# Order of the last projection units and the first attention steps in a fused attention and FFN kernel

**Profiler page.** How to read it: one execution, slowest core, us unless ns; L and a number is a source line. 1 busy time by engine, 2 the same in 40 slices (tenths; PEclk the granted TensorE clock), 3 DMA queues, 4 the chain that set the end, 5 groups by cost and what they waited for, 6 DMA issues and landing times.

```text
span 832.3 us, 17327 instructions; the slowest of 8 cores (822.5 to 832.3 us)
## 1 busy us (share of the span) xinstructions
PE 748.4 (90%) x5728; PEld 366.4 (44%) x5808; DVE 580.7 (70%) x789; ACT 581.5 (70%) x804; POOL 422.8 (51%) x281
## 2 busy tenths in 40 slices
PE   0799899999836878798899999999999999999997
PEld 0344455555524445453344444444444444444443
DVE  2467766676646978866879796775876867868732
ACT  2499999999936555547999787776777676677700
POOL 1074867667875666836756454444443444444400
PEclk9999999999966989899999999999999999999999
DMA  9993453443495799668981144252352442623493
GB/s 178 179 207 76 90 126 103 106 102 64 74 186 86 201 231 219 188 215 211 165 166 50 54 131 126 74 177 77 101 154 76 127 127 76 178 78 101 129 304 124
DMA packets 75384, 113.06 MB, mean 136 GB/s; under 512 B 7296, under 2 KB 54400, under 8 KB 75040
## 3 DMA queue, kind: packets, MB, share of 16 engines
q1 hardware_dynamic: 58816, 84.53, 33.2%
q0 software_dynamic: 14032, 25.23, 20.8%
q10 hardware_dynamic: 2448, 2.19, 0.8%
HBM read 116.15 MB, written 29.39 MB: 175 GB/s over the span
## 4 chain that ended last, share of the span: by engine, by line
PE 47%; DMA 4%; SPq 1%; issue 1%; ACT 1%; POOL 0%; DVE 0%; ACTq 0%; DVEq 0%; POOLq 0%
PE PA L324 12%; PE PT L324 12%; PE PB L1052 12%; PE PA L1052 11%; DMA w1t<-w 2%; DMA w2big<-w2b 2%; SPq L1037 1%; SPq L1031 0%; ACT ix L1161 0%; ACT ghi L1179 0%; ACT L1161 0%; POOL ghi L1200 0%; ACT att L348 0%; POOL att L357 0%; ACT glo L1176 0%
## 5 line engine op out<-in xcount | busy, mean ns | idle before, releaser
L1200 POOL TENSOR_TENSOR ghi<-ghi,glo 128x512 f32<-128x512 f32 x128 | 187.4, 1464 | 217.6 <-ACT ghi L1179 217.4
L324 PE MATMUL PT<-xnT,w1t 128*128 128x512 bf16 x499 | 119.6, 379 | 2.6 <-PEq L414 2.0
L324 PE MATMUL PA<-xnT,w1t 128*128 128x512 bf16 x504 | 119.7, 379 | 1.9 <-DMA w1t<-w 1.2
L481 POOL TENSOR_TENSOR sv<-sv,bmean 128x1024 f32<-128x1024 f32 (+1 forms) x32 | 62.4, 1967 | 87.0 <-DVE bvar L581 87.0
L1098 DVE SCALAR_TENSOR_TENSOR ghi<-hm,ghi 128x512 f32<-128x512 int32 x128 | 105.8, 826 | 0.4 <-POOL ghi L1200 0.4
L1102 DVE SCALAR_TENSOR_TENSOR yq<-glo,ghi 128x512 int32<-128x512 f32 x128 | 100.1, 782 | 0.2
L1176 ACT ACTIVATE glo<-ix,cg 128x512 f32<-128x512 bf16 x128 | 90.9, 711 | 0.3
L1179 ACT ACTIVATE ghi<-ix,cg 128x512 f32<-128x512 bf16 x128 | 90.9, 710 | 0.0
L324 PEld LDWEIGHTS PT<-xnT,w1t 128*128 128x128 bf16 x512 | 50.0, 98 | 62.1 <-issue 1.8
L1140 DVE SCALAR_TENSOR_TENSOR hm<-PT,b1s,ix 128x512 int32<-128x512 f32 x64 | 48.1, 751 | 41.5 <-ACT ix L1161 37.7
L324 PEld LDWEIGHTS PA<-xnT,w1t 128*128 128x128 bf16 x512 | 49.9, 98 | 61.4 <-issue 1.7
(11 more groups left out here) (133 smaller groups left out, 1267.7 us busy)
## 6 DMA issues: line engine op xcount, KB each, us to landing
w2t<-w2b SPq DMA_DIRECT2D x110, 256.0 KB, 2.9
xr<-xm SPq DMA_DIRECT2D x16, 512.0 KB, 6.4
w2b<-w POOLq DMA_DIRECT2D x16, 512.0 KB, 5.6
xa<-xm SPq DMA_DIRECT2D x16, 512.0 KB, 7.4
w1t<-w POOLq DMA_DIRECT2D x8, 1024.0 KB, 16.4
res<-att SPq DMA_DIRECT2D x16, 512.0 KB, 5.7
vw<-v_s SPq DMA_DIRECT2D x32, 192.0 KB, 5.1
xe<-res SPq DMA_DIRECT2D x24, 256.0 KB, 3.9
```

The costliest lines, as they stand in the source:

```text
L324: ins = pe.matmul(ps1(g), w1t[:, (i // 4) * 4096 + kc * 512 + (i % 4) * 128:(i // 4) * 4096 + kc * 512 + (i % 4 + 1) * 128], xnT[:, kc * T ...
L481: gp.tensor_tensor(s, s, m.unsqueeze(2).broadcast_to([np_, H, D]), ALU.subtract).then_inc(p_c, 1)
L1200: gp.tensor_tensor(ghi[g % 3][:], ghi[g % 3][:], glo[g % 3][:], ALU.subtract).then_inc(f_dg, 1)
```

**Timings so far.**

- median of three runs: 829.4 us
- profiled execution: 833.84 us, its span 832.3 us (slowest of 8 cores, 822.5 to 832.3)
- PE busy: 748.4 us, 90%
- DVE busy: 580.7 us, 70%
- ACT busy: 581.5 us, 70%
- POOL busy: 422.8 us, 51%
- projections: to about 234 us
- attention: about 229 to 382 us
- FFN: from about 378 us, to the end

**Reference program.**

```python
xn = layernorm(x)
q = ln(silu(xn @ Wq)); k = ln(silu(xn @ Wk)); v = silu(xn @ Wv)      # ln over each head of 64
wp = silu(xn @ Wwin + bwin)                                          # 2 columns per head
width = sigmoid(wp[:, :H]) * 8 + 0.5; sharp = sigmoid(wp[:, H:]) * 9.5 + 0.5
scores = stack([sum(q * k_pad[w:w + L]) for w in range(17)]) * D ** -0.5
mask = sigmoid((width - rel) * sharp)
attn = softmax(scores - (1 - mask) * 1e4)
a = silu(sum(attn[w] * v_pad[w:w + L] for w in range(17)) @ Wout)
out = x + a + ffn(xn)                                                # w1 1024x4096, w2 4096x1024
```

**Patch.**

- The two halo units (1,16) and (2,16) and the halo token tile move from the end of the projections to the middle, behind tile 9. With them the halo pair becomes pair 10 and the halo keys are written in the loop.
- The last units are now (0,14) (1,14) (0,15) (3,0) (1,15) (2,14) (2,15). The last three take slots 1, 2 and 1, so that slot 0, where the scores go, is free sooner.
- Value loads 0 to 2 are issued ahead of the stores of the last two value tiles; the stores use their buffers in the order of the units.
- The scores of tile 0 stand ahead of the last but one unit, those of tile 1 ahead of the last one (before: ahead of the last one, and behind it). The masks of tiles 0 and 1 follow the width columns sooner on ScalarE; exp of tile 0 comes behind the last eviction.
- Two casts of w2 to bf16 move from the end of the projections to pairs 9 and 10. The load of wo still follows the last query unit, now behind the first mask argument.
- The last pair, (0,15) and (1,15), is scaled, transposed and copied inside attention, around step 2 and 3, instead of ahead of its first output products. The first three loads of w1 come one step later in the order of GpSimd.
- The padding of pn is cleared alone, not the whole tile.

```diff
         units = [(p, t) for p in (0, 2, 1) for t in range(4)]
-        units += [(p, t) for t in range(4, 14) for p in range(3)]
-        units += [(0, 14), (1, 14), (1, 16), (0, 15), (3, 0), (1, 15), (2, 16), (2, 14), (2, 15)]
+        units += [(p, t) for t in range(4, 10) for p in range(3)] + [(1, 16), (2, 16)]
+        units += [(p, t) for t in range(10, 14) for p in range(3)]
+        units += [(0, 14), (1, 14), (0, 15), (3, 0), (1, 15), (2, 14), (2, 15)]
...
+        bank = [i % 3 for i in range(NU - 3)] + [1, 2, 1]
+
         def slot(i):
-            return (PA[:, 0:1024], PA[:, 1024:2048], PB[:, 0:1024])[i % 3]
+            return (PA[:, 0:1024], PA[:, 1024:2048], PB[:, 0:1024])[bank[i]]
...
 # sync
+                        if t == 14:
+                            v_stored(13)
+                            for k in range(3):
+                                sync.wait_ge(p_n, LAST - 2 + k)
+                                value_load(k)
                         sync.wait_ge(p_silu, evicted[i])
...
-                            sync.wait_ge(p_n, LAST)
-                            for k in range(3):
-                                value_load(k)
...
 # gpsimd
-                for b in range(17):
-                    if b == 16:
-                        gp.wait_ge(w_np, 1)
-                        mask_arg(gp, 0)
-                        gp.wait_ge(x_n, 17)
-                        mask_arg(gp, 1)
-                        gp.wait_ge(p_ssq, LAST + 2)
-                        gp.memset(pn[0][:], 0.0).then_inc(c_pad, 1)
...
+                for b in range(16):
                     centre(b)
+                    normalise(b)
+                    if 1 <= b <= 14:
+                        w2_cast(b - 1)
+                    if b in (9, 10):
+                        w2_cast(b + 5)
+                gp.wait_ge(w_np, 1)
+                mask_arg(gp, 0)
+                gp.wait_ge(p_mm, evicted[units.index((0, 15))])
+                gp.dma_start(out=wo[:].rearrange("p (kc j) -> p kc j", j=E),
+                             in_=Wout.rearrange("(kc p) j -> p kc j", p=128)).then_inc(s_wo, 16)
+                gp.wait_ge(x_n, 17)
+                mask_arg(gp, 1)
+                gp.wait_ge(p_ssq, LAST + 1)
+                pad(0)
+                centre(16)
                 gp.wait_ge(t_tr, ev_n[lns[LAST - 1]] + 1)
-                gp.memset(pn[1][:], 0.0).then_inc(c_pad, 1)
-                normalise(16)
+                pad(1)
                 for n in range(2, NT + 3):
                     if n == 4:
-                        gp.wait_ge(t_cp, n_ev)
+                        gp.wait_ge(p_n, LAST + 2)
                     if n < NT:
                         mask_arg(gp, n)
-                    if n in (4, 7, 10):
-                        w1_load(gp, (n - 4) // 3)
+                    if n == 3:
+                        normalise(16)
+                    if n == 5:
+                        gp.wait_ge(t_cp, n_ev)
+                    if n in (5, 8, 11):
+                        w1_load(gp, (n - 5) // 3)
...
 # vector
-                inverse_dev(16)
...
                     if m >= 0:
                         weights(m)
+                    if it == 2:
+                        inverse_dev(16)
...
 # scalar
-                    if i == UW + 3:
-                        mask(a, 0)
-                        mask(a, 1)
-                        exponential(0)
...
+                    if i == UW + 1:
+                        mask(a, 0)
+                    if i == UW + 2:
+                        mask(a, 1)
+                    if i == NU - 1:
+                        exponential(0)
...
                 values(0)
-                n_out(lns[LAST])
-                n_out(lns[LAST + 1])
...
+                    if n == 2:
+                        n_out(lns[LAST])
+                        n_out(lns[LAST + 1])
...
 # tensor
-                    if i == NU - 1:
-                        pe.wait_ge(p_silu, evicted[UW + 2])
+                    if i == NU - 2:
+                        pe.wait_ge(p_silu, evicted[max(j for j in range(NU) if bank[j] == 0)])
                         pe.wait_ge(k_halo, 1)
                         score_products(pe, 0)
+                    if i == NU - 1:
+                        pe.wait_ge(c_lg, 1)
+                        score_products(pe, 1)
...
-                pe.wait_ge(c_lg, 1)
-                score_products(pe, 1)
                 pe.wait_ge(c_lg, 2)
                 score_products(pe, 2)
                 turn(0)
-                pe.wait_ge(p_silu, NU - 1)
+                pe.wait_ge(p_silu, evicted[NU - 2])
                 value_products(0)
-                for u in lns[LAST:]:
-                    if u == lns[LAST]:
-                        pe.wait_ge(c_pt, 1)
-                    pe.wait_ge(p_n, ln_of[u] + 1)
-                    transposes(ev_n[u], nbt(ln_of[u]), 128)
...
                     value_products(n)
+                    if n == 2:
+                        pe.wait_ge(c_pt, 3)
+                        for u in lns[LAST:]:
+                            pe.wait_ge(p_n, ln_of[u] + 1)
+                            transposes(ev_n[u], nbt(ln_of[u]), 128)
```

More of the change, by code:

```diff
@@ L235, in build_nc @@
         units = [(p, t) for p in (0, 2, 1) for t in range(4)]
-        units += [(p, t) for t in range(4, 14) for p in range(3)]
-        units += [(0, 14), (1, 14), (1, 16), (0, 15), (3, 0), (1, 15), (2, 16), (2, 14), (2, 15)]
+        units += [(p, t) for t in range(4, 10) for p in range(3)] + [(1, 16), (2, 16)]
+        units += [(p, t) for t in range(10, 14) for p in range(3)]
+        units += [(0, 14), (1, 14), (0, 15), (3, 0), (1, 15), (2, 14), (2, 15)]
         NU = len(units)
         UW = units.index((3, 0))
-        xo = [t for t in range(15)] + [16, 15]
+        xo = [t for t in range(10)] + [16] + [t for t in range(10, 16)]
         xk = {t: k for k, t in enumerate(xo)}
@@ L243, in build_nc @@
         ln_of = {i: l for l, i in enumerate(lns)}
-        pairs = [lns[2 * b:2 * b + 2] for b in range(15)] + [lns[30:31], lns[31:33]]
+        HALO = 10
+        pairs = [lns[2 * b:2 * b + 2] for b in range(HALO)] + [lns[20:21]] + \
+            [lns[2 * b - 1:2 * b + 1] for b in range(HALO + 1, 17)]
         pair_of = {u: b for b, p in enumerate(pairs) for u in p}
@@ L250, in rows_of, with v_stores @@
             return 128 if t < NT else 16
+        vo = [t for p, t in units if p == 2]
+        vk = {t: j for j, t in enumerate(vo)}
+        def v_stores(slot, upto):
+            return 16 * sum(2 if vo[j] == NT else 1 for j in range(slot, upto, 3))
         def shape_of(b):
-            return (16, 16) if b == 15 else (128, 32)
+            return (16, 16) if b == HALO else (128, 32)
         due = {i: [] for i in range(NU + 5)}
@@ L265, in steps @@
         def steps(lag, moved):
-            at = [(moved.get(k, 3 * k - lag), k) for k in range(4, 17)]
+            first = {k: min(i for i in range(NU) if units[i][0] < 2 and units[i][1] == xo[k]) for k in range(4, 17)}
+            at = [(moved.get(k, first[k] - lag), k) for k in range(4, 17)]
             return {i: [k for j, k in at if j == i] for i in range(NU + 5)}
[L269 to L272, removed]
+        stats_at = steps(10, {4: 1, 5: 6, 6: 8, 7: 9, 11: 23, 12: 26, 13: 28, 14: 31, 15: 34, 16: 37})
+        dev_at = steps(7, {4: 3, 5: 6, 6: 12, 11: 26, 12: 29, 13: 31, 14: 34, 15: 37, 16: 40})
+        norm_at = steps(6, {4: 4, 5: 7, 6: 13, 7: 16, 11: 27, 12: 30, 13: 32, 14: 35, 15: 38, 16: 41})
+        turn_at = steps(2, {4: 11, 6: 17})
         ev_x = {k: k for k in range(4)}
@@ L284, in build_nc @@
                 n_ev += 1
-        svl = at("svl", OT + 20480, [128, E], F32)
+        svl = [at("svl%d" % i, LO + 12288 - 4096 * i, [128, E], F32) for i in range(2)]
         nbl = [at("nbl%d" % i, LO + 2048 * i, [128, E], BF16) for i in range(2)]
@@ L291, in svt, with before @@
         def svt(l):
-            return svl if l == LAST + 1 else sv[l % 4]
+            return svl[l - LAST] if l >= LAST else sv[l % 4]
         def nbt(l):
             return nbl[l - LAST] if l >= LAST else nb[l % 4]
+        bank = [i % 3 for i in range(NU - 3)] + [1, 2, 1]
         def slot(i):
-            return (PA[:, 0:1024], PA[:, 1024:2048], PB[:, 0:1024])[i % 3]
+            return (PA[:, 0:1024], PA[:, 1024:2048], PB[:, 0:1024])[bank[i]]
+        def before(i):
+            return max([j for j in range(i) if bank[j] == bank[i]], default=-1)
         def tslot(e):
@@ L430, in value_load, with v_stored @@
                                        ).then_inc(c_vld[k % 3], 16)
+                def v_stored(t):
+                    for r in range(3):
+                        sync.wait_ge(v_st[r], v_stores(r, vk[t] + 1))
                 for k in range(4):
@@ L446, in _ @@
                     if p == 2:
-                        vs = vst[t % 3]
+                        j = vk[t]
+                        vs = vst[j % 3]
+                        if t == 14:
```

(48 more changed lines are left out.)

25 lines of the change are left out of this document (15 added, 10 removed).

**Forecast.** No engine full; a chain from the last projections into attention bounds the kernel. Gain 8 to 12 us, 2 to 3 given back, clock worth 1 to 3, bubble about 1: about 9 us less, 820 us, range 811 to 827.

**After the run.** New time over old: 1.0203, so slower.

The changed kernel takes 848.28 us (median of five runs, 846.16 to 861.06) against 831.45 us for the kernel before on the same chip (median of five). The ratio is 1.0203, 95% interval 1.0162 to 1.0244: slower by about 17 us. The forecast was 820 us. The ratio leaves out one execution of the changed kernel (861.06 us) in which the cores of one die ran at a lower granted clock than the others.

What follows compares the result with a forecast made beforehand.

Steps and rivals of the forecast that it cites:

- a bubble of about 1 us: Middle of the projections: the halo units moved there may leave TensorE idle for about 1 us.
- The sum: Width columns' end to first output products: 28 to 32 us instead of 40, a gain of 8 to 12 us.
- Score work under the last value units: Transition into attention: score and mask work starts under the last two value units, within the 8 to 12 us gain.
- The 5 us wait for the value loads: Value products before attention: value loads issued ahead of wo, so their 5 us wait should go.
- wo comes last: First output products: wo, issued only some 5 us ahead of the last value unit's end, probably comes last.
- Steps 2 and 3 give 2 to 3 us back for the last pair: Attention steps 2 and 3: the last pair's work, moved there, gives back 2 to 3 us of the gain.
- More clock: TensorE into attention: less idling keeps the clock higher, groups like the 5.96 us one shrink, worth 1 to 3 us.
- The rest moves whole: Attention and FFN follow in order, so the rest moves forward whole: about 9 us, to 820 us.
- The strongest way to the other side: Attention: early start waited away at first w1 loads, new mask waits cost 3 to 4 us; about 833 us, no separate chance.

**Why the prediction was wrong.**

**The main cause: an x load that nobody looked at.** It is the largest of the parts that could be told apart, 6 to 8 of the 15 to 17 us, and not the whole. Four casts of w2, issued within 5.6 us around the short halo pair, delay the load of an x tile to 21 to 24 us on about half of the cores. These cores wait 10.8 to 13.8 us for it on VectorE and end about 12 us behind the others (842.6 against 830.9 us in the profiled execution), and the time is that of the slowest core. With all casts put back to their old places the loss shrank from 2.03% and 1.79% (two measurements of the change, 848.28 and 847.38 us) to 1.07% (840.81 us, 0.73 to 1.40). With the scores and the last pair back in their old order and only the burst left in, it was 1.32% (844.65 us), with the burst taken out as well 0.62% (839.42 us). Both ways the burst is worth 0.7 to 1.0%, each difference uncertain by about 0.5%. A third way is less clear: with the two extra casts moved to earlier pairs the wait was gone as well, and the loss was 1.60% (0.82 to 2.38). The trouble needs both of its halves: double casts in the old order of units changed nothing (833.1 against 834.4 us, ratio 0.9982; x loads landed after at most 13.6 us), and the halo units in the middle without the double casts gave no wait either. The prediction dealt with the halo units in the middle by "a bubble of about 1 us", and did not count the moved casts at all; this is the step that failed at the largest price. Even without the wait for x that stretch grew: from a unit ahead of every difference in order (at about 129 us) to the end of the width columns TensorE took 85.4 us before and 90.7 after, 4.0 of these 5.3 us the work that was moved in and 1.3 the bubble, which the forecast of 1 us fits.

**The sum counted a moved unit as a gain.** The prediction took 8 to 12 us off the way from the end of the width columns to the first output products, and that way held the halo value unit, of which it says itself that it is only moved. By its own terms it had to take these 3.6 us off again and would have come to about 824 us. That is a slip of the sum, and not its largest error.

**Score work under the last value units: failed, at a price of about 4 us in the mean span of a core.** The prediction let scores and masks start under the last two value units for nothing, and put the first output products 28 to 32 us behind the width columns instead of 40. They came after 33.2 us, against 39.2 on average before, and 4.0 of these 6 us are the halo value unit and its transposes, which only changed their place. The reason is the order on TensorE. The scores of tile 1 were put ahead of the last value unit, and they need the logits of tile 0, which need the mask, which needs the width columns by way of four engines. TensorE waited 5.9 to 7.2 us there with the last value unit behind the wait, and the unit then took 4.8 to 5.8 us instead of 3.6, on one core at a granted clock of 0.62 where it had been 1.00 ahead of the wait; the exp of tile 0 stood behind that unit's eviction. With the scores of tile 1 put back behind the unit, and the casts apart, the first output products came 3.5 us sooner, and the mean span of a core fell by 4.3 us, from 836.8 to 832.5 us (by the sixteenth output products 2.1 us of it are seen in the profiled executions). In the time of the slowest core the difference (1.60 to 0.91% over before) is not clear of noise.

**The 5 us wait for the value loads: right, but worth little.** It is gone: over the cores it was 3.6 to 11.1 us before and nothing after (on core 1 8.95 us, where the loads land after 3.9 us instead of 15.8, medians). Other engines' work, which lay under that wait, then came last: the value products wait 1.37 us for ScalarE's copy of the turned weights.

**wo comes last: not in the changed kernel.** There the first output products wait for ScalarE's oT. With the scores of tile 1 put back and the products sooner it became true on two of eight cores, which waited 2.21 and 1.53 us for wo.

**Steps 2 and 3 give 2 to 3 us back for the last pair: mis-sized.** The three steps from the first to the fourth output products take 35.0 us instead of 28.4, so 6.6 are given back. That alone undoes all that was gained ahead of them. With the casts apart and the last pair put back ahead of them they took 28.4 us, and the first output products came 6.4 us later than with the casts apart alone; the sixteenth came at the same time (384.7 and 384.6 us). So the work of the last pair costs the same at both places; that at neither it lies under another engine's longer work is a reading of these two numbers, not shown by itself.

**More clock: half right.** In the stretch it was aimed at the granted clock rose from 0.54 and 0.67 to 0.67 and 0.76. But the groups that were to shrink, the first output products, took 5.2 us on average instead of 5.5, so of the forecast 1 to 3 us hardly anything came. Over the whole span it did not rise: 0.973 to 0.975 on the cores without the wait for x and 0.964 to 0.970 on those with it, against 0.971 to 0.979 before. The new stops of TensorE, amid the projections and ahead of the last value unit, were each followed by a unit at a lower clock (0.59 and 0.62) where it had run at 1.00.

**The rest moves whole: right.** The FFN took 450 to 453 us on every core of both kernels, so what a core lost by its sixteenth output products it lost at the end.

**The strongest way to the other side** was named with a time of 833 us. Its second half, new waits on masks costing 3 to 4 us, is what happened. Its first half, an early start that is waited away later in attention, is not seen in the changed kernel: from the fourth to the sixteenth output products an undisturbed core took 93.9 us against 95.0. It is seen in part where the start did come sooner: with the scores of tile 1 put back, 2.4 of the 3.5 us gained were lost again by the sixteenth output products, for a reason that no run shows. The x load was not in it.

The sum, for a core without the wait for x, from the start of each stage on TensorE: 5.3 us more up to the width columns and 1.0 less by a start that varies from execution to execution, 6.1 less up to the first output products, 6.8 more in the next three steps, 1.1 less behind; that is some 4 us, as the start of the sixteenth output products shows (380.9 against 376.9). The forecast had 9 us less in its place. The wait for x adds 11.6 us on the cores that have it, of which 6 to 8 us reach the time of the slowest core, since without it other cores are late for other reasons. With the burst, the scores and the last pair all undone the kernel is still 0.62% over before; about 2 us of it are seen in the stages, the rest is not explained. One thing that differs is how long TensorE stops in the middle of a group of matmuls with no wait in the profile: 3.3 and 3.1 us per core from the first to the sixteenth output products in the two kernels with the old order (the kernel before, and the same with two casts moved), 5.6 to 9.8 us in every run with the new one. Whether they cost the missing time isn't shown.

The Trainium skill, "DMA: Bandwidth & Descriptors", section "Issuing engines are not separate DMA queues", says that transfers started from SyncE and from GpSimd run on the same 16 DMA engines and interleave. The trace agrees: x loads are issued by SyncE and casts by GpSimd, and yet the x load went from 6.3 to 24.1 us beside four casts.

**What to carry to other kernels.**

A transfer that is moved off a crowded stretch lands in another one: before moving it, list the loads in flight there, with the time from issue to first use, and check what a second change does to the spacing of their issues (here a pair with a single short unit halved it, from 11.7 to 5.6 us). And compare the cores of one execution: here half of them looked almost as before. On an engine that works in order, work that depends on a long chain through other engines belongs behind work that is ready, even where it would be nice to have it early. And before pricing a move, subtract what only changes its place, and look for the time at the new place as well as the one freed at the old.

**What the runs showed of the hardware.**

- The longest landing of an x load (512 KB) between 120 and 225 us, core by core: 6.4 to 9.8 us where casts of 512 KB come one at a time, 8.8 to 13.7 us where two of them go out together, and 12.1 to 24.2 us with four within 5.6 us. On core 0, from 158 to 188 us, 124 GB/s were moved with the burst, at a DMA share of 0.81, and 100 GB/s at 0.45 in the kernel before.
- Which cores have the long landing changes from execution to execution (0, 3, 4, 6; then 0, 2, 5, 6; then 1, 3, 5, 6), but it is about half of them each time, with 21 us and more on one side and 16 us and less on the other, and nothing between.
- Two VectorE operations on 128x32 elements, each of which takes 0.19 us elsewhere in the trace, took 2.33 and 1.43 us ahead of the first logits (changed kernel, core 0). The first began while GpSimd issued the load of wo and ended 0.06 us behind the mask argument that followed (241.41 to 242.89 us); the second began 0.09 us behind the start of GpSimd's next one (243.03) and ended 0.05 us behind its end. The Trainium skill, "SBUF — State Buffer", section "SBUF: two separate sides", says that VectorE operations with two SBUF inputs and GpSimd operations that read SBUF share a port pair that the one that starts first holds for its whole instruction. By that rule a short operation pays for a long one, and the trace agrees for the second; for the first it agrees as to the end.
